# Edge attention in a four-layer graph network: order of TensorE's sums and weights, and where a tile of nodes is closed

## The diff under test

Four edits in the attention:

- On TensorE, the weights of the next chunk's second pair (`weigh(k + 1, b + 1, 1)`) are issued ahead of the second half of the sum (`add(k + b, 1)`), no longer behind it.
- `finish` leaves the tile loop. All 25 tiles are closed behind the loop, in five groups of five, each operation on five tiles at once; multiplying by `any_edge` and adding x are part of each group. The last group waits for the last tile's sums.
- At a tile's end the copies of the maximum and of the sums no longer each wait for their own end; the wait stands where the result is first used. The swap of the maximum is spread over the step, and the number of chunks is read ahead of the step.
- GpSimd stores a group's five tiles when that group is closed.

```diff
@@ -1598,7 +1598,7 @@
         best = s.sb("best", [P, HALF, C2])
         top_all = s.sb("top_all", [P, TILES + 2, D, D])
         sums_all = s.sb("sums_all", [P, TILES + 2, 2 * C2])
-        ratio = s.sb("ratio", [P, C2])
+        ratio = s.sb("ratio", [P, GROUP, D, D])
         ft = s.sb("ft", [P, TILES + 2, D])
         any_edge = s.sb("any_edge", [P, TILES])
         zeros = s.sb("zeros", [P, 2 * C2])
@@ -1611,8 +1611,8 @@
         wa_ps = s.ps("wa_ps", [P, 2, 2 * C2])
         t_ps = s.ps("t_ps", [P, CHUNK, P], BF16)
         sum_ps = s.ps("sum_ps", [P, 2 * C2])
-        w_in, zeroed, w_ready, chain0, chain_r, chain_t, chain_f, chain_k = map(
-            s.sem, ("w_in", "zeroed", "w_ready", "chain0", "chain_r", "chain_t", "chain_f", "chain_k"))
+        w_in, zeroed, w_ready, chain0, chain_r, chain_t, chain_k = map(
+            s.sem, ("w_in", "zeroed", "w_ready", "chain0", "chain_r", "chain_t", "chain_k"))
         flat_in, counts_ready, ids_ready, masked, turned, ea_t_ready, w_done, w_used = map(
             s.sem, ("flat_in", "counts_ready", "ids_ready", "masked", "turned", "ea_t_ready", "w_done", "w_used"))
         subbed, exped, num_ready, scaled, sums_done, stored, sums_zero = map(
@@ -1694,9 +1694,9 @@
                     pool.wait_ge(ids_ready, settled(pool, reg, zeroed, k + (r * 2 + 2)))
                     pool.dma_start(flat[:], g.flat_d[1]).then_inc(flat_in, 16)
                     pool.wait_ge(flat_in, settled(pool, reg, zeroed, r * 16 + 32))
-                pool.wait_ge(chain0, END_STEPS)
 
                 for t in range(TILES):
+                    pool.wait_ge(chain0, END_STEPS - (6 * (TILES // GROUP - 1 - t // GROUP) + (t < TILES - GROUP)))
                     n = min(P, N - t * P)
                     pool.indirect_dma_start(out[:], bass.IndirectOffsetOnAxis(g.node_i[0:n, t:t + 1], 0),
                                             ft[0:n, t + 2, :], None).then_inc(stored, 16)
@@ -1763,8 +1763,8 @@
                             weigh_act(k + (b + 1), b + 1)
                             add(k + b, 0)
                             weigh(k + (b + 1), b + 1, 0)
+                            weigh(k + (b + 1), b + 1, 1)
                             add(k + b, 1)
-                            weigh(k + (b + 1), b + 1, 1)
                             turn(k + (b + 2), (b + 2) % 4)
                         pe.reg_add(k_reg, k_reg, 4)
                     k = pe.snap(k_reg)
@@ -1775,9 +1775,8 @@
                         add(k + b, 0)
                         if b < 3:
                             weigh(k + (b + 1), b + 1, 0)
+                            weigh(k + (b + 1), b + 1, 1)
                         add(k + b, 1)
-                        if b < 3:
-                            weigh(k + (b + 1), b + 1, 1)
                         if b < 2:
                             turn(k + (b + 2), b + 2)
                     pe.reg_add(k_reg, k_reg, 4)
@@ -1901,19 +1900,23 @@
                     sums = sum_ps[:].rearrange("p (i a j) -> p i a j", i=D, a=2)
                     dve.tensor_tensor(sums, sums, decay.broadcast_to([P, D, 2, D]), ALU.mult).then_inc(scaled, 1)
 
-                def finish(c, at):
-                    sums = sums_all[:, at, :].rearrange("p o (i a j) -> p (o i) a j", i=D, a=2)
-                    grid = ratio[:].rearrange("p (i j) -> p i j", i=D)
-                    c.step(dve.tensor_scalar(grid, sums[:, :, 1, :], 1e-30, None, ALU.max))
-                    c.step(dve.reciprocal(ratio[:], ratio[:]))
-                    c.step(dve.tensor_tensor(grid, grid, sums[:, :, 0, :], ALU.mult))
-                    c.step(dve.tensor_reduce(ft[:, at, :].rearrange("p o d -> p (o d)"), ratio[:].rearrange("p (i j) -> p j i", i=D), AX.X, ALU.add))
+                def finish(c, a, b):
+
+                    sums = sums_all[:, a:b, :].rearrange("p t (i a j) -> p t i a j", i=D, a=2)
+                    flat_r = ratio[:, 0:b - a].rearrange("p t i j -> p (t i j)")
+                    group, here = ratio[:, 0:b - a], ft[:, a:b, :]
+                    c.step(dve.tensor_scalar(group, sums[:, :, :, 1, :], 1e-30, None, ALU.max))
+                    c.step(dve.reciprocal(flat_r, flat_r))
+                    c.step(dve.tensor_tensor(group, group, sums[:, :, :, 0, :], ALU.mult))
+                    c.step(dve.tensor_reduce(here, group.rearrange("p t i j -> p t j i"), AX.X, ALU.add))
+                    c.step(dve.tensor_tensor(here, here, spread(any_edge[:, a - 2:b - 2], [P, b - a, D]), ALU.mult))
+                    c.step(dve.tensor_tensor(here, here, g.x[:, a - 2:b - 2, :], ALU.add))
 
                 def keep_sums(c, k, at):
                     dve.wait_ge(sums_done, k + 4)
-                    c.step(dve.tensor_copy(sums_all[:, at, :].rearrange("p o c -> p (o c)"), sum_ps[:]))
-
-                def step(c, k, swap):
+                    c(dve.tensor_copy(sums_all[:, at, :].rearrange("p o c -> p (o c)"), sum_ps[:]))
+
+                def step(c, k, swap, loaded):
 
                     def pair(p):
                         dve.wait_ge(w_done, k * PAIRS_DVE + (p + (2 * PAIRS_DVE + 1)))
@@ -1923,13 +1926,19 @@
                                           .unsqueeze(3).broadcast_to([P, 2, D, 2 * D]), ALU.mult).then_inc(w_used, 1)
 
                     pair(0)
+                    if swap is not None:
+                        swap[0]()
                     pair(1)
                     products(k, 0)
+                    if swap is not None:
+                        swap[1]()
+                    if loaded is not None:
+                        dve.wait_ge(chain_t, loaded)
                     rescale(k)
                     pair(2)
                     products(k, 1)
                     if swap is not None:
-                        swap()
+                        swap[2]()
                     dve.wait_ge(w_used, k * PAIRS_DVE + (PAIRS_DVE * EA_SETS + PAIRS_DVE))
                     dve.wait_ge(wa_used, k + 2)
                     grid = best[:].rearrange("p r (i j) -> p r i j", i=D)
@@ -1956,25 +1965,35 @@
                     with dve.Fori(0, TILES) as t:
                         k, was = dve.snap(k_reg), dve.snap(was_reg, min_val=1, max_val=TILES + 1)
                         done = r * TILES + t
-                        ct, cf = Chain(dve, chain_t, done * 4), Chain(dve, chain_f, done * 4)
+                        ct = Chain(dve, chain_t, done * 4)
                         now = bass.ds(t + 2, 1)
-
-                        def swap():
-                            top = e2(k, CHUNK, CHUNK + 1)
-                            ct.step(dve.tensor_copy(top_all[:, bass.ds(was, 1)], top))
-                            ct.step(dve.tensor_copy(top, top_all[:, now]))
+                        chunks = dve.value_load(counts_of(r)[:, bass.ds(t, 1)], min_val=2, max_val=2 * SPOTS - 1)
+                        first, top = k, e2(k, CHUNK, CHUNK + 1)
+
+                        def keep_top():
+                            ct(dve.tensor_copy(top_all[:, bass.ds(was, 1)], top))
+
+                        def load_top():
+                            ct.sync()
+                            ct(dve.tensor_copy(top, top_all[:, now]))
+
+                        def keep():
+                            keep_sums(ct, first, bass.ds(was, 1))
+
+                        def load():
+                            ct.sync()
+                            ct(dve.tensor_copy(sum_ps[:], sums_all[:, now].rearrange("p o c -> p (o c)")))
 
                         dve.reg_mov(was_reg, t + 2)
                         dve.reg_add(k_reg, k_reg, 1)
-                        step(Chain(dve, chain_k, k * ATT_STEPS), k, swap)
-                        finish(cf, bass.ds(t, 1))
-                        keep_sums(ct, k, bass.ds(was, 1))
-                        ct.step(dve.tensor_copy(sum_ps[:], sums_all[:, now].rearrange("p o c -> p (o c)")))
-                        chunks = dve.value_load(counts_of(r)[:, bass.ds(t, 1)], min_val=2, max_val=2 * SPOTS - 1)
+                        step(Chain(dve, chain_k, k * ATT_STEPS), k, (keep_top, load_top, ct.sync), None)
+                        keep()
+                        load()
+                        assert ct.n == 4, ct.n
                         with dve.Fori(1, chunks):
                             k = dve.snap(k_reg)
                             ck = Chain(dve, chain_k, k * ATT_STEPS)
-                            step(ck, k, None)
+                            step(ck, k, None, done * 4 + 4)
                             assert ck.n == ATT_STEPS, ck.n
                             dve.reg_add(k_reg, k_reg, 1)
                 k = dve.snap(k_reg)
@@ -1982,11 +2001,11 @@
                 rescale(k)
                 products(k, 1)
                 c = Chain(dve, chain0, before)
-                keep_sums(c, k, slice(TILES + 1, TILES + 2))
-                for at in (TILES, TILES + 1):
-                    finish(c, slice(at, at + 1))
```

(10 more changed lines are left out.)

## The program it belongs to

```python
def _L3_gnn_ref(feat, efeat, W_msg, b_msg, W_attn, b_attn, src, dst):
    ...
    w_m = (efeat @ W_msg + b_msg).reshape(E, in_f, -1)
    w_a = (efeat @ W_attn + b_attn).reshape(E, in_f, -1)
    h_src = feat[src][:, :, None]
    e1 = w_m * h_src
    e2 = w_a * h_src
    seg_max = jax.ops.segment_max(e2, dst, num_segments=N)
    ex = jnp.exp(e2 - seg_max[dst])
    denom = jax.ops.segment_sum(ex, dst, num_segments=N)
    attn = ex / denom[dst]
    ft = jax.ops.segment_sum(e1 * attn, dst, num_segments=N)
    return ft.sum(axis=1)
...
h = jnp.maximum(_layernorm(x, axis=-1), 0.0)
x = x + _L3_gnn_ref(h, edge_attr_16, L3_gnn_W_msg, L3_gnn_b_msg, L3_gnn_W_attn, L3_gnn_b_attn, src, dst)
```

## Baseline

| what | before |
|---|---|
| time, median of 3 runs | 3898.51 us (3886.71 to 3901.73) |
| time of the profiled execution | 3883.13 us |
| its span | 3881.5 us |
| mean granted TensorE clock | 0.875 |
| PE busy | 2713.3 us (70%) |
| DVE busy | 2628.4 us (68%) |
| ACT busy | 1680.7 us (43%) |
| POOL busy | 2379.9 us (61%) |

### One profiled run, no edit

The page is one execution under the profiler, slowest core; times in us unless marked ns, Lnnn a source line. Parts: engine busy times, 40 slices in busy tenths (PEclk is TensorE's granted clock), DMA queues, the critical chain, the costliest instruction groups (busy, mean ns, idle before and its releaser), DMA issues. The chain is left out here.

```text
span 3881.5 us, 61976 instructions
## 1 busy us (share of the span) xinstructions
PE 2713.3 (70%) x16391; PEld 1497.4 (39%) x16392; DVE 2628.4 (68%) x4558; ACT 1680.7 (43%) x5461; POOL 2379.9 (61%) x2433
## 2 busy tenths in 40 slices
PE   0008587935888889888885378777777787777773
PEld 0007577823544455454443133333333233333331
DVE  6529633214665666666664588888888888888884
ACT  3405534002222222232221266666666666666661
POOL 4040144437777777777774777777767676766762
PEclk9999977757999999999998588888988888888886
DMA  7100010035666666666673111011111001011100
GB/s 263 36 10 0 14 47 8 8 32 149 169 174 168 170 174 168 167 174 170 162 175 78 28 17 16 17 16 17 15 16 17 16 15 16 15 16 15 16 14 13
DMA packets 154108, 272.56 MB, mean 70 GB/s; under 512 B 82849, under 2 KB 101778, under 8 KB 152483
## 3 DMA queue, kind: packets, MB, share of 16 engines
q0 software_dynamic: 98784, 237.54, 25.6%
q1 hardware_dynamic: 53579, 18.26, 2.2%
q10 hardware_dynamic: 1688, 16.01, 1.0%
HBM read 245.69 MB, written 26.75 MB: 70 GB/s over the span
## 5 line engine op out<-in xcount | busy, mean ns | idle before, releaser
L1688 POOL DMA_INDIRECT att_hs<-h_table,att_ids x896 | 1026.7, 1146 | 421.8 <-issue 260.9
L1323 POOL DMA_INDIRECT shf_rows<-sheaf_table,shf_ids x896 | 887.8, 991 | 300.3 <-issue 292.0
L1738 PE MATMUL att_sum_ps<-att_e,all_const 128*128 x1808 | 960.4, 681 | 139.4 <-DVE att_sum_ps L1902 139.4
L1815 ACT ACTIVATE att_e<-att_wa_ps,att_hs 128x32 f32<-128x32 f32 x3584 | 652.1, 403 | 248.5 <-PE att_wa_ps L1723 248.5
L1373 PE MATMUL shf_sum_ps<-shf_rows,shf_spread_msg 128*128 x1792 | 704.2, 527 | 2.7 <-DVE shf_spread_msg L1524 2.7
L1738 PEld LDWEIGHTS att_sum_ps<-att_e,all_const 128*128 128x128 f32 x1808 | 384.5, 218 | 633.3 <-issue 617.3
L1920 DVE TENSOR_TENSOR att_e<-att_w_ps,att_hs x336 | 404.5, 1216 | 126.2 <-PE att_w_ps L1730 84.6
L1373 PEld LDWEIGHTS shf_sum_ps<-shf_rows,shf_spread_msg 128*128 128x128 f32 x1792 | 325.2, 197 | 216.7 <-issue 59.4
L1824 ACT ACTIVATE att_e<-att_e 128x1024 f32<-128x1024 f32 x224 | 260.6, 1164 | 220.0 <-DVE att_e L1943 220.0
L1730 PE MATMUL att_w_ps<-att_w,att_ea_t 128*128 128x512 bf16 x672 | 212.5, 400 | 192.0 <-DVE att_e L1920 192.0
L1943 DVE TENSOR_TENSOR att_e<-att_e x224 | 294.2, 1354 | 3.8
(11 more groups left out here) (351 smaller groups left out, 3791.5 us busy)
## 6 DMA issues: line engine op xcount, KB each, us to landing
ea_parts<-early_ea_parts ACTq DMA_DIRECT2D x11, 1420.0 KB
shf_rows<-sheaf_table,shf_ids POOLq DMA_INDIRECT x896
att_hs<-h_table,att_ids POOLq DMA_INDIRECT x896, 2.5
early_ea<-in_edge_attr SPq DMA_DIRECT2D x11, 568.0 KB, 10.4
sheaf_table<-n_hot SPq DMA_DIRECT2D x25, 204.0 KB, 1.9
chunk_lists<-off_no_lists SPq DMA_DIRECT2D x2, 972.0 KB
shf_flat<-chunk_lists POOLq DMA_DIRECT2D x2, 972.0 KB, 5.6
att_flat<-chunk_lists POOLq DMA_DIRECT2D x2, 972.0 KB, 5.4
```

The source lines that it names most:

```text
L1323: pool.indirect_dma_start(rows[:, q, e, :], None, g.table_d[:], bass.IndirectOffsetOnAxis(ids[:, q, e:e + 1], 0)).then_inc(gathered[q % 2] ...
L1688: pool.indirect_dma_start(hs[:, q % EA_SETS, e, :], None, g.h_d[:], bass.IndirectOffsetOnAxis(ids[:, q % EA_SETS, e:e + 1], 0)).then_inc(g ...
L1738: mm = pe.matmul(sum_ps[:], g.const[:, C_EYE:C_EYE + P], slots(k + 3, r, r + 1).rearrange("p r i a j -> p (r i a j)"), start=False, stop=F ...
L1815: mul = act.activation(e12[:, b % 4, 2 * PAIRS_DVE + r, i].rearrange("p a j -> p (a j)"), wa_ps[:, r, i * 2 * D:(i + 1) * 2 * D], ACT.Copy ...
```

## A guess before measuring

VectorE was taken to set the attention loop's pace, with GpSimd's gathers limiting the gain: 3898.5 - 115 (loop) + 33 (work behind the loop) = 3816 us, with 3772 to 3862 us holding it 8 times in 10.

## Timing with the edit

New time over old: 0.9622, so faster.

The changed kernel took 3748.75 us (median of 3 runs, 3744.75 to 3751.84) against 3898.51 us, a ratio of 0.9622 (95% interval 0.9588 to 0.9657): 149.8 us faster, 23 us below the range that was given.

The account below looks back on a forecast made before the run.

Parts of the forecast that it names:

- GpSimd will not allow all of it: Attention loop: GpSimd's nine gathers a chunk, 13.0 us, let through only 115 us of the almost 190 us off VectorE's path.
- The fear: Attention loop: VectorE's denser work slows GpSimd's gathers; at worst about 14.3 us a chunk, the kernel ending at about 3930 us.
- VectorE's wait for the weighted messages of the second pair of edges: Attention loop: with these messages made ahead of the sum's second half, 84.6 us of waiting leave VectorE's path.
- A tile's end: Attention loop: from first closing operation to next chunk's first product, 6.75 us become about 2.6; 104 us over 25 tiles.
- The end of the kernel: Behind the loop: closing in groups of five at 2.9 us a tile; 54.7 us become about 88, giving back 33 us.

## Looking back

### Why the kernel got faster by more than was forecast

**The main cause.** VectorE's own path set the loop, and the change shortened it by 177.3 us (1662.9 to 1485.6 us from the first gather to the last product); behind the loop 27.9 us came back. With TensorE's order alone changed the kernel took 83.2 us less, 81.0 of them in the loop; with all but TensorE's order changed it took 61.9 us less, 92.2 us off the loop and 27.9 onto the end. Moving the closing of the tiles behind the loop, and nothing else, took 65.1 us off the loop; the other 27.1 of the 92.2 belong to the waits at the tiles' ends and the early read of the chunk counts.

**The step that failed: "GpSimd will not allow all of it".** The forecast took about 190 us off VectorE's path and then let only 115 us through, because GpSimd issued nine gathers a chunk at 1.44 us each and had 157.9 us of reserve, of which some was to stay and the gathers were to get slower. The loop lost 177.3 us. The forecast's limit failed in three places:

- The whole reserve was used: GpSimd's waits for VectorE fell from 157.9 to 0.9 us.
- The gathers of source and edge rows got quicker, 1148.0 us to 1133.0 us for the same 1008, although VectorE ran denser beside them. The fear was not empty: with TensorE's order alone changed they took 1175.0 us.
- The loop ends later than the last gather, by 59.2 us before and 45.8 us after. These 13.4 us, saved where no gather runs any more, were never under GpSimd's limit.

That gives room for what VectorE gained. From first to last gather the loop lost 163.9 us (1603.7 to 1439.8): 157.0 of waiting for VectorE and 15.0 in quicker gathers, less 8.2 in longer gaps and waits for ScalarE; 13.4 came behind the last gather. What GpSimd did cost was measured by taking one of the eight gathers of source rows out of each chunk: the loop got 2.6 us shorter, where the forecast had withheld 74 us. It is level, however: a ninth gather of source rows in each chunk made the changed loop 118.8 us longer, and the loop of the kernel before 10.0. Had the gathers kept the 1175.0 us that they took with TensorE's order alone, they would have cost the changed loop up to 42 us (an estimate, 1175.0 - 1133.0); that they came out quicker was nothing the forecast could count on, and why they did is not shown.

**Why 1.44 us was no fixed price.** A gather that starts well within VectorE's product of exponentials and messages, both in SBUF, ends only 0.81 to 0.83 us after that product; this holds for all 181 of them in the kernel before and all 210 in the changed one (those that start from 0.1 us into the product to 0.15 us ahead of its end). The pair product, VectorE's product of two edges' weighted messages and their source features, reads one operand from PSUM: all 209 gathers of the kernel before that start under it took 0.94 to 0.96 us, and all 241 of the changed one 0.94 to 0.95. The 24 that start under a reciprocal in the kernel before took 0.94 to 0.95 too. From the changed kernel's timeline:

```profile
2999.53 2.35 DVE L1923 TENSOR_TENSOR att_e<-att_w_ps,att_hs  x2
...
3000.74 0.94 POOL L1688 DMA_INDIRECT att_hs<-h_table,att_ids  x1 [0.30 <-issue]
...
3001.80 1.21 DVE L1893 TENSOR_TENSOR att_e<-att_e  x1
3001.99 1.84 POOL L1688 DMA_INDIRECT att_hs<-h_table,att_ids  x1 [0.30 <-issue]
```

The gather at 3000.74 starts under the pair product (PSUM and SBUF) and takes 0.94 us; the one at 3001.99 starts under the product of 3001.80 to 3003.01 (SBUF and SBUF) and ends at 3003.83, 0.82 us behind it. The delay hangs on when a gather starts, not on how many there are: above 0.945 us each, the gathers took 195.5 us before, 222.4 with TensorE's order alone changed, 180.4 after, and 159.3 us with a ninth gather in each chunk of the changed kernel.

On this the Trainium skill, "SBUF — State Buffer", section "Who interferes with whom", says that a VectorE instruction with two SBUF inputs contends with a GpSimd instruction that reads SBUF, and that one with at most one SBUF input, outside the 2-port modes, doesn't. These gathers, which take their row numbers from an SBUF tile, agree: 0.94 to 0.96 us under the pair product, up to 1.93 us under the other. The same section says that an earlier probe saw `tensor_tensor` not stalling DMA; for these gathers, which are indirect DMAs, this trace differs, and the measurement decides. Whether it is the reading of the row numbers that waits was not tested apart.

**The steps that held.** VectorE's wait for the weighted messages of the second pair of edges: forecast 84.6 us off its path, measured 81.0 us alone and 85.1 us on top of the rest. A tile's end: forecast 6.75 us down to about 2.6, 104 us over 25 tiles; measured 6.68 down to 2.72 on average, 99.0 us. These 2.72 hold 1.28 us of waiting for TensorE's last sum (32.0 us in all), a wait that the forecast didn't name. With TensorE's old order that wait is 47.4 us, the end takes 3.34 on average, and the pair waits 92.7 us, not 84.6; so without the new order all the rest brought the loop 92.2 us. The end of the kernel: forecast 88 us behind the last product and 33 us given back, measured 82.6 and 27.9, with 2.69 us a tile closed where 2.9 was estimated.

**What was overlooked in the range.** Without any limit by GpSimd the forecast's own terms give 3898.5 - 189 + 33 = 3743 us, 6 us from the result; two errors partly cancel there, a loop gain 12 us too large and an end 5 us too long. The range began at 3772 us and left out the case in which the second engine runs level and costs next to nothing.

### What to carry to other kernels

An engine's reserve is what it waited for the bottleneck, and a change can use nearly all of it before much is lost, as here, where 157.9 us went down to 0.9: weigh a gain against the whole reserve, and count apart the part of the loop in which that engine has no work any more. The reserve itself isn't fixed: the time of the same 1008 gathers went up by 27 us with one of the edits and down by 15 with all of them. When an engine's instructions are slowed by another's, look at which instructions do it and when they start, before taking their mean as a price. A chain of waits that runs through an engine (here 24% of the span through GpSimd) doesn't say what a faster engine would bring; taking some of its work out does (2.6 us of the loop).

### What the runs showed of the hardware

- An indirect gather of 128 rows of 64 bytes took 0.94 us on GpSimd with 0.30 us to the next one; started well within VectorE's product of two operands in SBUF (1.21 us), it took up to 1.93 us, and ended 0.81 to 0.83 us after that product.
- VectorE's reciprocal took 1753 ns for 256 float32 elements a partition and 8153 ns for 1280, 6.25 ns an element, where the product of two such tiles took 425 and 1492 ns (1.04 ns an element). So groups of five saved only about 0.12 us a tile on the reciprocal.
- The mean granted TensorE clock from 2250 to 3600 us was 0.87 before and 0.90 after, with TensorE busy for 1039 and 1121 us of these 1350. How much of the 177.3 us is due to the clock was not measured apart.
